# Opening both row buffers of a gather at once, and zeroing the sums behind the first selection

## The diff under test

`SUB` becomes 1, so that each quarter of a turn has a semaphore of its own and its products wait for its four gathers alone. The indices of turns 0 and 1 are loaded once, in the preparation, into a tile that stays; at the start of a layer GpSimd issues the gathers for both buffers from it with no wait, and its loop begins with the second pair of turns. The load of the second pair's indices is no longer held back by the first rows. VectorE makes the selection of turn 0 first and zeroes one half of the sums after it; ScalarE fills the other half with zeros.

```diff
--- before.py
+++ after.py
@@ -17,7 +17,7 @@
 E = 212500
 GROUP = 4
 TURN = 4
-SUB = 2
+SUB = 1
 BANKS = TURN // SUB
 SLOTS = GROUP * TURN
 TURNS = -(-E // (P * SLOTS))
@@ -184,6 +184,8 @@
             (m.gate_w[:, :, :], m.in_gate_w.rearrange("(k p) n -> p k n", p=P)),
             (m.gate_b[:, :], m.in_gate_b.rearrange("(o n) -> o n", o=1).to_broadcast([P, NE])),
             (m.wgt[:, 0:NCH], m.in_wgt),
+            (m.first_idx[:, 0, :], m.in_src[0]),
+            (m.first_idx[:, 1, :], m.in_src[1]),
         ]
 
         with nc.Block("prepare") as block:
@@ -420,13 +422,13 @@
             @block.sync
             def _(sp):
                 for u in range(2):
-                    sp.dma_start(idx[:, u, :], m.in_src[u]).then_inc(idx_loaded[u], 16)
                     mix.load(sp, u, u)
                 mix.load_weights(sp)
                 dense.load_weights(sp)
 
                 def turn(i, u):
-                    sp.wait_ge(rows_loaded[u][BANKS - 1], 16 * GROUP * SUB * i)
+                    if not isinstance(i, int) or i > 1:
+                        sp.wait_ge(rows_loaded[u][BANKS - 1], 16 * GROUP * SUB * i)
                     sp.dma_start(idx[:, u, :], m.in_src[bass.ds(2 * i + u, 1)].rearrange("o p c -> (o p) c")
                                  ).then_inc(idx_loaded[u], 16)
                     if has_tile(i, u):
@@ -451,16 +453,21 @@
 
             @block.gpsimd
             def _(pool):
-                with pool.Fori(0, loops) as i:
+                def fetch(u, of):
+                    for k in range(SLOTS):
+                        nc.gpsimd.indirect_dma_start(
+                            out=rows[:, u, k, :], out_offset=None, in_=source,
+                            in_offset=bass.IndirectOffsetOnAxis(ap=of[:, u, k:k + 1], axis=0)
+                        ).then_inc(rows_loaded[u][k // (GROUP * SUB)], 16)
+
+                for u in range(2):
+                    fetch(u, m.first_idx)
+                with pool.Fori(1, loops) as i:
                     for u in range(2):
-                        pool.wait_ge(idx_loaded[u], 16 * i + 16)
-
-                        wait_apart(pool, rows_used[u], i + 1, m.pool_passed)
-                        for k in range(SLOTS):
-                            nc.gpsimd.indirect_dma_start(
-                                out=rows[:, u, k, :], out_offset=None, in_=source,
-                                in_offset=bass.IndirectOffsetOnAxis(ap=idx[:, u, k:k + 1], axis=0)
-                            ).then_inc(rows_loaded[u][k // (GROUP * SUB)], 16)
+                        pool.wait_ge(idx_loaded[u], 16 * i)
+
+                        wait_apart(pool, rows_used[u], i, m.pool_passed)
+                        fetch(u, idx)
 
             @block.vector
             def _(dve):
@@ -473,11 +480,11 @@
                     dve.wait_ge(rel_ready, 2 * t + 2)
                     selection(u).then_inc(sel_ready, 1)
 
-                nc.vector.memset(m.agg[:, :, :], 0.0).then_inc(agg_zeroed, 1)
+                take(0, 0)
                 mix.dve_begin(dve)
+                nc.vector.memset(m.agg[:, 0, :], 0.0).then_inc(agg_zeroed, 1)
                 dense.dve_begin(dve)
-                take(0, 0)
-                dve.wait_ge(agg_zeroed, 1)
+                wait_apart(dve, agg_zeroed, 2, m.passed)
 
                 def turn(i, u):
                     t = 2 * i + u
@@ -524,6 +531,9 @@
             @block.scalar
             def _(act):
                 mix.act_begin(act)
+                nc.scalar.copy(m.agg[:, 1, :].rearrange("p (n w) -> p n w", w=WIN),
+                               m.zeros[:, 0:WIN].rearrange("p (o w) -> p o w", o=1).to_broadcast([P, AGG // WIN, WIN])
+                               ).then_inc(agg_zeroed, 1)
 
                 def turn(i, u):
                     dense.act(act, i, u, 0, turn_added)
@@ -540,7 +550,6 @@
             @block.tensor
             def _(pe):
 
-                pe.sem_inc(rows_used[0], 1)
                 mix.pe_begin(pe)
                 dense.pe_begin(pe)
 
@@ -554,7 +563,8 @@
                     for g in range(TURN):
                         if g % SUB == 0:
                             pe.wait_ge(rows_loaded[u][g // SUB], 16 * GROUP * SUB * (i + 1))
-                        last = window_products(g, u, rows_used[1 - u] if g == 0 else None)
+                        past = rows_used[1 - u] if g == 0 and not before_first(i, u, 1) else None
+                        last = window_products(g, u, past)
                         if g < TURN - 1:
                             mix.pe(pe, i, u, 1 + g)
                         if g == TURN - 2:
@@ -1930,6 +1940,7 @@
         m.table = sb("table", [1, TURNS, TURN + 2], I32)
         m.again = sb("again", [1, 2], I32)
         m.cols = sb("cols", [P, WIN])
+        m.first_idx = sb("first_idx", [P, 2, SLOTS], I32)
         m.eps = sb("eps", [P, 1])
         m.ident = sb("ident", [P, P])
         m.upto = sb("upto", [P, P])
```

## What the kernel has to compute

```python
def _gcn_layer(x, W, b, edge_weight, edge_src, edge_dst):
    support = x @ W
    msgs = support[edge_src] * edge_weight[:, None]
    agg = jax.ops.segment_sum(msgs, edge_dst, num_segments=N_NODES)
    return agg + b

xn = _layernorm(x, axis=-1)
x = x + gnn(xn, ...) + mix(xn, ...)     # gnn: elu(layer 2(elu(layer 1(xn))))
x = x + ffn(_layernorm(x, axis=-1))
```

## Baseline

| | |
|---|---|
| time, median of 3 runs | 5138.18 us (5135.38 to 5139.31) |
| span of the profiled execution | 5134.5 us |
| GpSimd busy | 3474.6 us (68%) |
| TensorE busy, products | 4113.3 us (80%) |
| VectorE busy | 2643.0 us (51%) |
| 400 to 2200 us (layer 1): GpSimd, TensorE busy, granted clock | 1362.26 us, 1362.28 us, 0.73 |
| 2400 to 4400 us (layer 2): GpSimd, TensorE busy, granted clock | 1494.28 us, 1777.47 us, 0.94 |

### Profiler output for the unedited kernel

How to read it: one execution, slowest core, us unless ns; L and a number is a source line. 1 busy time by engine, 2 the same in 40 slices (tenths; PEclk the granted TensorE clock), 3 DMA queues, 4 the chain that set the end, 5 groups by cost and what they waited for, 6 DMA issues and landing times. The chain is left out here.

```text
span 5134.5 us, 87736 instructions
## 1 busy us (share of the span) xinstructions
PE 4113.3 (80%) x24996; PEld 3765.1 (73%) x24997; DVE 2643.0 (51%) x9389; ACT 846.1 (16%) x2617; POOL 3474.6 (68%) x3768
## 2 busy tenths in 40 slices
PE   0477777777777777759989898899888998689998
PEld 0476776767766667658888888888888887568887
DVE  7433333333333333345676666666666765554444
ACT  2001000010000000001222222222222221241111
POOL 0577777777777777757777777777777777235554
PEclk9867777777777777658999999999999998599999
DMA  7444444444444444434455545555555455322222
GB/s 212 134 116 119 117 118 118 119 118 118 118 119 118 118 118 119 115 84 118 138 148 148 152 145 146 145 153 146 146 150 150 144 146 152 99 68 76 73 73 69
DMA packets 361208, 639.48 MB, mean 125 GB/s; under 512 B 105581, under 2 KB 230381, under 8 KB 360989
## 3 DMA queue, kind: packets, MB, share of 16 engines
q0 software_dynamic: 171840, 469.16, 32.2%
q1 hardware_dynamic: 181621, 155.12, 9.9%
q10 hardware_dynamic: 7632, 13.77, 0.7%
HBM read 548.73 MB, written 89.00 MB: 124 GB/s over the span
## 5 line engine op out<-in xcount | busy, mean ns | idle before, releaser
L403 PEld LDWEIGHTS sums<-sel,rows 128*128 128x128 f32 x13312 | 1939.0, 227 | 782.7 <-DMA rows<-xn,idx 414.2
L403 PE MATMUL sums<-sel,rows 128*128 128x64 f32 x13312 | 1944.8, 310 | 688.9 <-DMA rows<-xn,idx 312.1
L460 POOL DMA_INDIRECT rows<-xn,idx x1664 | 1577.9, 948 | 644.8 <-issue 634.1
L460 POOL DMA_INDIRECT rows<-h,idx x1664 | 1585.7, 953 | 578.8 <-issue 527.1
L411 DVE TENSOR_SCALAR sel<-cols,rel_now,wgt_now 128x64 f32<-128x64 f32 x3360 | 781.8, 338 | 7.8
L417 DVE TENSOR_TENSOR agg<-agg,sums 128x128 f32 x832 | 240.6, 289 | 786.0 <-issue 570.0
L612 DVE TENSOR_TENSOR pre<-z,b_g 128x256 f32<-128x256 f32 x98 | 41.6, 425 | 558.2 <-PE z L607 558.2
L1816 PE MATMUL e_hidden_ps<-tokens_t,w 128*128 128x256 f32 x1248 | 277.9, 381 | 0.9 <-ACT tokens_t L1840 0.9
L1828 PE MATMUL y_ps<-w,e_hidden 128*128 128x256 f32 x1248 | 277.0, 380 | 0.0
L987 PE MATMUL hidden_ps<-xt,w 128*128 128x128 f32 x1568 | 250.1, 282 | 21.2 <-ACT msg_t L1108 21.0
L1816 PEld LDWEIGHTS e_hidden_ps<-tokens_t,w 128*128 128x128 f32 x1248 | 238.5, 191 | 34.1 <-ACT tokens_t L1840 1.3
(11 more groups left out here) (227 smaller groups left out, 4701.9 us busy)
## 6 DMA issues: line engine op xcount, KB each, us to landing
rows<-xn,idx POOLq DMA_INDIRECT x1664
rows<-h,idx POOLq DMA_INDIRECT x1664
w<-in_ffn_w SPq DMA_DIRECT2D x16, 1024.0 KB, 7.8
ln_rows<-in_x SPq DMA_DIRECT2D x52, 256.0 KB
xn<-ln_normed ACTq DMA_DIRECT2D x52, 256.0 KB, 4.4
kv_tile<-xn SPq DMA_DIRECT2D x98, 128.0 KB, 2.2
h<-h_rows SPq DMA_DIRECT2D x98, 128.0 KB, 2.1
tile<-xn SPq DMA_DIRECT2D x98, 128.0 KB
```

The source lines that it names most:

```text
L403: last = nc.tensor.matmul(sums[:, g, h, :], rows[:, u, k, h * P:(h + 1) * P], sel[:, u, k, :], start=(c == 0), stop=(c == GROUP - 1))
L460: nc.gpsimd.indirect_dma_start(out=rows[:, u, k, :], out_offset=None, in_=source, in_offset=bass.IndirectOffsetOnAxis(ap=idx[:, u, k:k + 1 ...
```

## Forecast, written ahead of the run

The prediction took GpSimd's one-by-one gathers to set the pace in both layers, with TensorE nearly as full in layer 2. It summed 9.1 + 9.7 + 5.2 + 3.7 - 1 = 27 us, so 5138 becomes 5111 us, range 5094 to 5127.

## Timing with the edit

New time over old: 0.992, so faster.

The changed kernel took 5098.17 us (median of 4 runs, 5093.54 to 5106.81) where the kernel before, on the same chip, took 5138.75 us. The ratio is 0.992 with a 95% interval of 0.9906 to 0.9934: 41 us less, and the interval reaches from 34 to 48 us. The profiled execution has a span of 5095.7 us, against 5134.5 us before.

The account below looks back on a forecast made before the run.

Parts of the forecast that it names:

- GpSimd sets the pace: Both layers: GpSimd issues 1664 gathers one by one, some 0.95 us each, its remaining idle nearly all 0.30 us issue steps.
- The pauses of GpSimd between its first and second sixteen gathers: Start of each layer: GpSimd's holes of 9.38 and 10.02 us were expected to close, gaining 9.1 and 9.7 us.
- The means: Layer starts: both buffers open and the selection first were together to close both holes, 9.1 and 9.7 us.
- The wait for the indices: Before each layer's first gather: kept indices spare the wait for their load, 2.6 us per layer, 5.2 in the sum.
- What these loads cost: Preparation: two more small loads may cost a microsecond, counted as -1 in the sum.
- The end of layer 1: Last two quarters of layer 1: the third's 3.67 us of products run before the last rows land, gaining 3.7 us.
- The end of layer 2: End of layer 2: the prediction counted no gain there.
- Earlier products ending GpSimd's waits in layer 2: Layer 2: more gain would come if earlier products also ended GpSimd's waits; no size given, outside the sum.
- The way to slower: Layer 2: quarter waits lower TensorE's granted clock, 0.94 to 0.92, adding 39 us, about 5150 us; slower by over 0.2%: 0.05.

## Review

### Why the prediction came out

The prediction said 5111 us with a range of 5094 to 5127; measured were 5098.17. The direction and the place held, the gain was half as large again (41 us where 27 were forecast), and one of the means was credited with work that it doesn't do. The main cause is the order of VectorE's work at the start of a layer: with the zeroing moved behind the first selection and split over VectorE and ScalarE, and nothing else, the kernel took 25 us less (ratio 0.9952, 0.9935 to 0.9969), where the whole change took off 41. The second cause is the wait by quarters: alone it took off 12 us (ratio 0.9976, 0.9966 to 0.9986); its trace has 5.1 and 6.6 us of gain at the ends of the two layers and 4.1 us in the later turns of layer 2.

That the sum came so near is in part luck. In the two traces, 38.8 us apart, the places that the sum counted gained 27.9 us where it had 27, but by errors that cancel: the start of layer 2 gave more, the stretch of layer 1 and the indices less. What lies beyond came from two places that the sum left out, the end of layer 2 (6.1 us) and the later turns of layer 2 (7.3 us).

- GpSimd sets the pace: right. In the changed kernel's layer 1 its 1632 loop gathers have 497.1 us of idle time ahead of them, and 0.30 us each, the usual step from one to the next, makes 490. A gather's interval in the profile ends with the work of issuing, not with the arrival of the rows: layer 1's last gather ran from 2235.22 to 2236.17, and the products that wait for its rows began at 2239.97, 3.8 us on. The Trainium skill, page "Perfetto Trace Analysis", section "DMA Instruction — SWDGE (GPSIMD)", says that the interval that a profile shows for such a DMA ends when its descriptors have been made and not when the data has moved; those 3.8 us agree.
- The pauses of GpSimd between its first and second sixteen gathers (9.1 us and 9.7 us forecast): both closed. Layer 1 from first to last gather got only 6.9 us shorter, as the gathers themselves took 2.3 us more in this execution (1580.2 us of busy time, 1577.9 before); with the zeroing moved and split alone it got 9.9 us shorter. In layer 2 the size was too small: behind the pause of 10.02 us stood another wait for TensorE's products, 3.47 us ahead of the third set of gathers, and the first four turns went from 93.0 us to 80.5, 12.5 us. Before:

```profile
2328.70 0.95 POOL L460 DMA_INDIRECT rows<-h,idx  x1 [3.47 <-PE sums L403]
```

- The means: the prediction let both open buffers and the early selection close the pauses together. This step failed. With the buffers open from kept indices, but the zeroing in front, the gain was 6 us (ratio 0.9988, 0.9978 to 0.9998): GpSimd ran through 32 gathers and then stood 15.22 us in layer 2. And the early selection with the split zeroing did as much alone (0.9952) as it did together with the open buffers and kept indices (0.9953, 0.9937 to 0.997). Opening the second buffer is not measurable beside it, in intervals of some 9 us to either side.
- The wait for the indices (2.6 us in each layer): mechanism right, size too large. Layer 2's first gather moved from 2.62 to 0.68 us behind the stage's first load, 1.9 us; the way to layer 1's shortened by 1.7 us, with the two more loads paid. What these loads cost, a microsecond in the sum, is below the spread: VectorE's wait for the last of the preparation's loads was 6.94 us before and 7.34 us after, but 5.51 us with the zeroing moved and split alone, where no load was added.
- The end of layer 1 (3.7 us): 4.9 us in this pair of traces. The piece of dense product between the third and fourth quarters, 2.02 us, also runs before the last rows now, so the whole way from the third quarter's first matmul to the fourth's (2248.29 to 2253.57, 5.3 us) no longer stands behind them.
- The end of layer 2, "nothing": this term was missed. From the last gather to the expert stage it went from 36.2 to 30.1 us; the four kernels with a wait by halves (before, and three variants) have 36.2 to 37.0 us there, the two with a wait by quarters 29.6 and 30.1. TensorE is nearly full in the middle of the layer, but at the end it waits for rows again. Before, its last two quarters waited 1.59 us for them:

```profile
4412.58 3.67 PE L403 MATMUL sums<-sel,rows 128*128 128x64 f32 x16 [1.59 <-DMA rows<-h,idx]
```

- Earlier products ending GpSimd's waits in layer 2 was named as a chance of more, outside the sum. More came: from turn 24 on the layer is 7.3 us shorter. The wait by quarters does it in the main, 4.1 to 4.8 us: with halves GpSimd first waits in turn 19 to 25, whether the products start early or not, and with quarters in turn 37. That each turn then ends earlier and so puts off the time when TensorE's lag reaches GpSimd was argued from this, not measured by itself.
- The way to slower, a lower granted clock in layer 2: it did not come. The windows of layer 2 after (length, busy time and count of PE, PEld, DVE, ACT, POOL, then granted clock, DMA share, GB/s):

```profile
2480.00:2880.00 400.00, 354.77 (x2670) 331.45 (x2670) 273.73 (x1034) 90.88 (x313) 302.83 (x320) 0.97 0.51 151
2880.00:3280.00 400.00, 361.82 (x2650) 337.96 (x2649) 274.90 (x1039) 89.66 (x312) 301.01 (x316) 0.95 0.50 147
3280.00:3680.00 400.00, 359.73 (x2666) 336.60 (x2665) 272.54 (x1031) 90.72 (x313) 298.47 (x313) 0.96 0.51 149
3680.00:4080.00 400.00, 357.55 (x2639) 334.49 (x2638) 275.17 (x1038) 89.06 (x311) 296.96 (x312) 0.96 0.50 146
```

The granted clock is 0.95 to 0.97 in all four, nearly all of the upper of its two levels (2.4 GHz), as in the same windows of before. In layer 1 (150 to 2260 us) it did fall, from 0.73 to 0.70, and the busy time of the products rose from 1579.88 to 1625.35 us; with the wait by quarters alone it was 0.71 and 1620.31 us. GpSimd lost nothing by it there: 490 of the 497.1 us of idle time ahead of its loop gathers are the usual steps of 0.30 us.

### What to carry to other kernels

When the engine that sets the pace stands still at the start of a stage, follow the release back to the first thing that it needs: here a buffer, from a product, from a selection, that stood behind 21 us of filling (by its row in the profile) which nobody needed yet. Move that work back before adding a buffer: a buffer opened alone carried the pause 16 gathers further on. And a finer wait gave 4 to 5 us in the 80 streaming turns of layer 2, but 5 and 6 to 7 us at the two ends, by the work that no longer stands behind the last transfer; count it at every end where the engine waits for rows, not only in the stage where it is idle most.

### What the runs showed of the hardware

VectorE's row for zeroing 12608 float32 in each partition lasts 10.56 us, and 21.07 us for 25216. These rows seem shorter than the time that the fills took. Ahead of the short fill stand 2.57 us of idle time, and ahead of the long one 6.42, that nothing in the profile accounts for; 1.13 us of the 6.42 stand ahead of layer 1's first VectorE instruction also where that is a copy for the selection. An estimate from these numbers is 13.1 us for the short fill and 26.4 us for the long one, so before, the selection stood behind some 26 us. ScalarE, copying zeros, filled 12608 in a row of 10.70 us.

In layer 1 GpSimd's 16 gathers a turn kept their step of 1.25 us through these fills and through TensorE's earlier start.
